# First counts a block later, x tiles loaded between operands, constants between skip tiles

### Which function is being tuned?

```python
def gnn(x, src, dst):
    q, k, v = heads(x @ Wq + bq), heads(x @ Wk + bk), heads(x @ Wv + bv)
    alpha = einsum('ehc,ehc->eh', q[dst], k[src]) / sqrt(512)
    attn = segment_softmax(alpha, dst)            # duplicates of an edge count
    agg = segment_sum(attn[:, :, None] * v[src], dst).reshape(n, H * 512)
    x_attn = agg + x @ Wskip + bskip
    h = x_attn @ Wlin + blin + x_attn[:, :512]
    return gamma * (h - mean(h)) / sqrt(var(h) + 1e-5) + beta

x = x + gnn(layernorm(x), src, dst)
# the FFN reads two nibbles and three flags of layernorm(x), computes one of
# three MLPs (160 wide), rounds its output and adds two one-hots of 16 columns
x = x + ffn(layernorm(x))
```

### What does the change do?

The counts of block (1, 0) move behind block (1, 1). SyncE issues the first x load before it waits for the product stores, and waits for three of them instead of four before the second. Skip tiles 0 and 1 are split in halves, with the constants and broadcasts between them; the two banks of the skip tiles are exchanged, and the first score tile waits for nine emptied skip tiles instead of ten. In the tail, GpSimd computes the factors of the last tile ahead of the gate of the tile before it; the gate and the bias are separate functions with scratch of their own for each parity.

```diff
--- before.py
+++ after.py
@@ -273,6 +273,7 @@
         feats = put("feats", [P, 3, ROW_FEAT], F32R)
         z_low = [put(f"z_low{i}", [P, Z_LOW], F32) for i in range(2)]
         junk = put("junk", [P, D], BF16)
+        flag_pool = put("flag_pool", [P, 4], F32)
         hot_pool = put("hot_pool", [P, 32], F32)
         assert at[0] <= first_at + 2 * 2 * PLANES * NP, at[0] - first_at
 
@@ -326,7 +327,8 @@
         s_w = [small[0:R, 72 + OPS * i:72 + OPS * i + OPS] for i in range(2)]
         s_gate = [small[0:R, 78 + i:79 + i] for i in range(2)]
         s_b2 = [small[0:R, 80 + i:81 + i] for i in range(2)]
-        s_act, s_flag, s_part = small[0:R, 82:83], small[0:R, 83:86], small[0:R, 86:89]
+        s_act, s_flag = [small[0:R, 82:83], flag_pool[0:R, 0:1]], [small[0:R, 83:86], flag_pool[0:R, 1:4]]
+        s_part = small[0:R, 86:89]
         s_sel, hot = [small[0:R, 90 + 2 * i:92 + 2 * i] for i in range(2)], small[0:R, 96:128]
 
 
@@ -409,6 +411,10 @@
         def raw(n):
 
             return early[n - 2] if n in (2, 3) else stage[n % 2]
+
+        def skip_bank(t):
+
+            return ps_r[0:R, 0, :] if t % 2 == 0 else ps_o[0:R, :]
 
         def half_cols(i):
 
@@ -489,11 +495,11 @@
             for n in (4, 5):
                 sp.wait_ge(first_lo, 2 * KC)
                 sp.dma_start(stage[n % 2][:], weights[n % 5][n // 5]).then_inc(stage_in[n % 2], 16)
-            for i in range(KC):
-                sp.wait_ge(prod_out[i], 16)
             full = R * (NT - 1)
             x_tiles = x[0:full, :].rearrange("(t p) n -> p t n", p=R)
             sp.dma_start(x_aside[:], x_tiles[:, 0:X_ASIDE, :]).then_inc(x_in, 16)
+            for i in range(KC - 1):
+                sp.wait_ge(prod_out[i], 16)
             sp.dma_start(acc[:, X_ASIDE:NT - 1, :], x_tiles[:, X_ASIDE:NT - 1, :]).then_inc(x_in, 16)
             sp.wait_ge(pads_ready, 1)
             sp.dma_start(acc[0:LAST_ROWS, NT - 1, :], x[full:N, :]).then_inc(x_in, 16)
@@ -655,24 +661,31 @@
 
             def choice(t):
 
-                z, w = z_low[t % 2], s_w[t % 2]
+                z, w, act_, flag = z_low[t % 2], s_w[t % 2], s_act[t % 2], s_flag[t % 2]
                 pool.wait_ge(z_low_ready, t + 1)
-                link(nc.gpsimd.tensor_scalar(s_flag, z[0:R, 1:4], 0.5, None, ALU.is_gt))
-                nc.gpsimd.tensor_copy(w[:, 0:1], s_flag[:, 0:1])
-                link(nc.gpsimd.tensor_scalar(s_act, s_flag[:, 0:1], -1.0, 1.0, ALU.mult, ALU.add))
-                link(nc.gpsimd.tensor_tensor(w[:, 1:2], s_act, s_flag[:, 1:2], ALU.mult))
-                nc.gpsimd.tensor_tensor(w[:, 2:3], s_act, w[:, 1:2], ALU.subtract).then_inc(choice_ready, 1)
+                link(nc.gpsimd.tensor_scalar(flag, z[0:R, 1:4], 0.5, None, ALU.is_gt))
+                nc.gpsimd.tensor_copy(w[:, 0:1], flag[:, 0:1])
+                link(nc.gpsimd.tensor_scalar(act_, flag[:, 0:1], -1.0, 1.0, ALU.mult, ALU.add))
+                link(nc.gpsimd.tensor_tensor(w[:, 1:2], act_, flag[:, 1:2], ALU.mult))
+                nc.gpsimd.tensor_tensor(w[:, 2:3], act_, w[:, 1:2], ALU.subtract).then_inc(choice_ready, 1)
+
+            def chosen_bias(t):
+
+                pool.wait_ge(choice_ready, t + 1)
+                link(nc.gpsimd.tensor_tensor(s_part, s_w[t % 2], b2_bc[0:R, :], ALU.mult))
+                nc.gpsimd.tensor_scalar(s_b2[t % 2], s_part[:, 0:1], s_part[:, 1:2], s_part[:, 2:3], ALU.add, ALU.add)
+
+            def chosen_gate(t):
+
+                w, gate, act_ = s_w[t % 2], s_gate[t % 2], s_act[t % 2]
+                nc.gpsimd.tensor_scalar(act_, s_flag[t % 2][:, 2:3], w[:, 2:3], w[:, 2:3], ALU.mult, ALU.subtract)
+                link(nc.gpsimd.tensor_scalar(gate, z_low[t % 2][0:R, 0:1], 0.5, 2.0, ALU.is_ge, ALU.mult))
+                nc.gpsimd.tensor_scalar(gate, act_, 1.0, gate, ALU.add, ALU.mult).then_inc(gate_ready, 1)
 
             def gates(t):
 
-                z, w, gate, b2 = z_low[t % 2], s_w[t % 2], s_gate[t % 2], s_b2[t % 2]
-                pool.wait_ge(choice_ready, t + 1)
-                nc.gpsimd.tensor_scalar(s_act, s_flag[:, 2:3], w[:, 2:3], w[:, 2:3], ALU.mult, ALU.subtract)
-                nc.gpsimd.tensor_scalar(gate, z[0:R, 0:1], 0.5, 2.0, ALU.is_ge, ALU.mult)
-                link(nc.gpsimd.tensor_tensor(s_part, w, b2_bc[0:R, :], ALU.mult))
-                nc.gpsimd.tensor_scalar(gate, s_act, 1.0, gate, ALU.add, ALU.mult)
-                nc.gpsimd.tensor_scalar(b2, s_part[:, 0:1], s_part[:, 1:2], s_part[:, 2:3], ALU.add,
-                                        ALU.add).then_inc(gate_ready, 1)
+                chosen_bias(t)
+                chosen_gate(t)
 
             def results(t):
 
@@ -722,9 +735,10 @@
             z_factors(NT - 2)
             h_factor(NT - 1)
             choice(NT - 2)
-            gates(NT - 2)
+            chosen_bias(NT - 2)
             z_factors(NT - 1)
             choice(NT - 1)
+            chosen_gate(NT - 2)
             gates(NT - 1)
             results(NT - 2)
 
@@ -1224,9 +1238,8 @@
             for t in range(NT):
 
                 dve.wait_ge(skip_done, t + 1)
-                bank = ps_o[0:R, :] if t % 2 == 0 else ps_r[0:R, 0, :]
                 nc.vector.scalar_tensor_tensor(out=acc[0:R, t, :], in0=vrow_bc[0:R, :], scalar=has[0:R, t:t + 1],
-                                               in1=bank, op0=ALU.mult, op1=ALU.add).then_inc(skip_free, 1)
+                                               in1=skip_bank(t), op0=ALU.mult, op1=ALU.add).then_inc(skip_free, 1)
                 dve.wait_ge(skip_free, t + 1)
                 nc.vector.tensor_tensor(acc[0:R, t, :], acc[0:R, t, :], srow_bc[0:R, :],
                                         ALU.add).then_inc(acc_ready, 1)
@@ -1529,8 +1542,9 @@
                     uv_parts(h, left, right)
                 if i == 0 and kind == K_PROD:
                     bias_rows(h, right)
-                if 0 < p <= NT:
-                    count_part(p - 1, i)
+                if 0 < p <= NT and (p, i) != (1, 0):
+                    for some in ((0, 1) if (p, i) == (1, 1) else (i,)):
+                        count_part(p - 1, some)
                 if p == 3 * H - 1 and i == 1:
                     cd_by_rows()
 
@@ -1644,6 +1658,20 @@
                                                       uv_rows[:, a, P * k:P * k + P], ident[0:2 * H, 0:2 * H])
                     ins.then_inc(uvT_done, 1)
 
+            def skip_part(t, some):
+
+                for k in some:
+                    if t == 0:
+                        pe.wait_ge(ksplit_ready, k + 1)
+                    ins = mm3(skip_bank(t), [xT[s][:, k, R * t:R * t + R] for s in range(2)],
+                              [prod[s][:, k, :] for s in range(2)], k == 0, k == KC - 1)
+                if KC - 1 in some:
+                    ins.then_inc(skip_done, 1)
+
+            pe.wait_ge(prod_free, 4 * (3 * H - 1) + 2)
+            pe.wait_ge(xt_free, NT)
+            skip_part(0, (0, 1))
+
             pe.wait_ge(cd_rows_saved, 1)
             for t in range(NT):
                 ins = nc.tensor.transpose(ps_s[0:R, 2 * H * t:2 * H * t + 2 * H], cd_rows[:, R * t:R * t + R],
@@ -1656,24 +1684,12 @@
             nc.tensor.matmul(ps_total, ones[0:R, 0:1], planesum[0:R].rearrange("p t b -> p (t b)"), start=True,
                              stop=True).then_inc(total_done, 1)
 
+            skip_part(0, (2, 3))
             pe.wait_ge(brow_saved, 1)
             nc.tensor.matmul(ps_bcast[0], sel[:, 0, :], rows, start=True, stop=True)
+            skip_part(1, (0, 1))
             nc.tensor.matmul(ps_bcast[1], sel[:, 1, :], rows, start=True, stop=True).then_inc(bcast_done, 1)
-
-            def skip_tile(t):
-                if t >= 2:
-                    pe.wait_ge(skip_free, t - 1)
-                o = ps_o[0:R, :] if t % 2 == 0 else ps_r[0:R, 0, :]
-                for k in range(KC):
-                    ins = mm3(o, [xT[s][:, k, R * t:R * t + R] for s in range(2)],
-                              [prod[s][:, k, :] for s in range(2)], k == 0, k == KC - 1)
-                ins.then_inc(skip_done, 1)
-
-
-            pe.wait_ge(prod_free, 12 * H)
-            pe.wait_ge(ksplit_ready, KC)
-            for t in range(2):
-                skip_tile(t)
+            skip_part(1, (2, 3))
             pe.wait_ge(total_ready, 1)
             missed = pe.value_load(total_i[0:1, 0:1], min_val=0, max_val=1)
             with pe.If(missed > 0):
@@ -1694,7 +1710,8 @@
                         step(t, False, False)
                     step(ET - 1, False, True)
             for t in range(2, NT):
-                skip_tile(t)
+                pe.wait_ge(skip_free, t - 1)
+                skip_part(t, range(KC))
 
             def score_side(h, local, g, part_, first=False):
 
@@ -1782,7 +1799,7 @@
                         ins.then_inc(out_ps, 1)
 
             pe.wait_ge(g_in, 16)
-            pe.wait_ge(skip_free, NT)
+            pe.wait_ge(skip_free, NT - 1)
             pe.wait_ge(brow_saved, 1)
```

### Where does the old version spend its time?

How to read it: one execution, slowest core, us unless ns; L and a number is a source line. 1 busy time by engine, 2 the same in 40 slices (tenths; PEclk the granted TensorE clock), 3 DMA queues, 4 the chain that set the end, 5 groups by cost and what they waited for, 6 DMA issues and landing times.

```text
span 1008.4 us, 13120 instructions
## 1 busy us (share of the span) xinstructions
PE 988.3 (98%) x4841; PEld 806.7 (80%) x4841; DVE 579.6 (57%) x1224; ACT 336.9 (33%) x530; POOL 105.6 (10%) x232
## 2 busy tenths in 40 slices
PE   8999999999999999999999999999999999999994
PEld 6767777678888888888888888888888888888883
DVE  6899997552355455226445542354555325788786
ACT  5355564202233233114222321232232213445353
POOL 2103101000000000000000000000000000345465
PEclk9999999999999999999999999999999999999997
DMA  7855554410152335104423430162334103543421
GB/s 289 321 188 193 225 188 184 156 49 1 42 198 54 105 81 170 43 1 120 146 79 91 156 98 1 26 200 67 105 79 162 52 1 81 154 124 100 142 82 39
DMA packets 43048, 115.82 MB, mean 115 GB/s; under 512 B 4960, under 2 KB 25306, under 8 KB 39660
## 3 DMA queue, kind: packets, MB, share of 16 engines
q1 hardware_dynamic: 38380, 98.20, 31.2%
q0 software_dynamic: 4608, 16.78, 4.2%
HBM read 70.07 MB, written 44.90 MB: 114 GB/s over the span
## 4 chain that ended last, share of the span: by engine, by line
PE 92%; DVE 3%; DMA 2%; issue 1%; ACT 1%; SPq 0%; DVEq 0%
PE ps_o L1500 9%; PE ps_o L1501 9%; PE ps_o L1502 9%; PE ps_r L1500 9%; PE ps_r L1501 9%; PE ps_r L1502 9%; PE ps_s L1501 9%; PE ps_s L1502 9%; PE ps_s L1500 9%; PE ps_t L1500 2%; PE ps_t L1501 2%; PE ps_t L1502 2%; DMA stage<-in_Wk 1%; PE ps_s L1578 1%; PE ps_s L1618 1%
## 5 line engine op out<-in xcount | busy, mean ns | idle before, releaser
L1501 PE MATMUL ps_s<-xT_lo,tT 128*128 128x512 f32 (+1 forms) x480 | 168.7, 351 | 0.0
L1502 PE MATMUL ps_s<-xT_hi,tT 128*128 128x512 f32 (+1 forms) x480 | 168.4, 351 | 0.0
L1500 PE MATMUL ps_s<-xT_hi,tT 128*128 128x512 f32 (+1 forms) x480 | 168.1, 350 | 0.0
L1500 PE MATMUL ps_o<-y,pT 128*128 128x512 f32 x380 | 148.6, 391 | 0.0
L1501 PE MATMUL ps_o<-y,pT 128*128 128x512 f32 x380 | 148.0, 389 | 0.0
L1502 PE MATMUL ps_o<-y,pT 128*128 128x512 f32 x380 | 148.0, 389 | 0.0
L867 ACT ACTIVATE prob<-prob,nbias 128x1250 f32<-128x1250 f32 x40 | 53.7, 1342 | 268.6 <-DVE nbias L1264 268.6
L1258 DVE CUSTOM_DVE_ANT_0 prob<-ps_s,maskb 128x1250 f32<-128x1250 f32 x40 | 58.2, 1456 | 128.5 <-issue 128.4
L1500 PEld LDWEIGHTS ps_s<-xT_hi,tT 128*128 128x128 f32 x480 | 90.6, 189 | 14.4 <-issue 0.4
L1501 PEld LDWEIGHTS ps_s<-xT_lo,tT 128*128 128x128 f32 x480 | 90.6, 189 | 14.0
L1502 PEld LDWEIGHTS ps_s<-xT_hi,tT 128*128 128x128 f32 x480 | 90.8, 189 | 12.6
(11 more groups left out here) (282 smaller groups left out, 1767.3 us busy)
## 6 DMA issues: line engine op xcount, KB each, us to landing
regrouped<-prob SPq DMA_DIRECT2D x156, 160.0 KB, 2.8
whole<-regrouped SPq DMA_DIRECT2D x39, 640.0 KB, 3.9
products<-prod_parts POOLq DMA_DIRECT2D x32, 512.0 KB, 3.6
gbuf<-products SPq DMA_DIRECT2D x4, 2048.0 KB, 8.2
mbuf<-products SPq DMA_DIRECT2D x4, 2048.0 KB, 9.0
stage<-in_Wskip SPq DMA_DIRECT2D x4, 1024.0 KB, 5.2
stage<-in_Wq SPq DMA_DIRECT2D x3, 1024.0 KB, 5.3
stage<-in_Wk SPq DMA_DIRECT2D x3, 1024.0 KB, 5.8
```

Of the source, the lines that this page charges most:

```text
L1500: nc.tensor.matmul(out_, a[0], b[0], start=start, stop=False)
L1501: nc.tensor.matmul(out_, a[0], b[1], start=False, stop=False)
L1502: return nc.tensor.matmul(out_, a[1], b[0], start=False, stop=stop)
```

### How fast was the old version?

| what | value |
|---|---|
| median of 3 runs | 1010.21 us (1009.58 to 1012.5) |
| profiled execution, its own time | 1010.38 us |
| its span in the trace | 1008.4 us |
| PE busy | 988.3 us (98%) |
| VectorE (DVE) busy | 579.6 us (57%) |
| ScalarE (ACT) busy | 336.9 us (33%) |
| GpSimd (POOL) busy | 105.6 us (10%) |
| chain that ended last | PE 92%, DVE 3%, DMA 2%, issue 1%, ACT 1% |

### What did the forecast say?

The prediction took TensorE to bound the kernel (98% of the span). It summed -3.6 -0.9 +2.7 +0.9 -0.3 us as -0.2, with perhaps another 1 us gained: likeliest 1009.0 us, range 1005.5 to 1011.8.

### Faster or slower?

New time over old: 0.9965, so close to no change.

The changed kernel took 1006.98 us (median of 11 executions, 1004.9 to 1008.97) against 1010.25 us before (11 executions). The ratio is 0.9965, 95% interval 0.9955 to 0.9976: 0.35% faster. The profiled execution took 1006.13 us; its span is 4.3 us shorter than before.

A forecast was written before the change was run, and what follows sets the result against it.

The forecast's parts named there:

- the small matmuls: Skip tiles and start: small matmuls hidden between skip operands, with a clean first wait, may give another 1 us.
- within 0.3%: Whole kernel: time changes by no more than 0.3% either way, chance 0.63; faster by more 0.28, slower by more 0.09.
- gives little: Start of the counting: moving the first count behind the next block alone brings little, as PE meets busy VectorE a block later.
- 3.6 us gained: Start of the counting: later first count and earlier x loads together, less a little lost later, gain 3.6 us.
- The start of the counting: First count moved behind the next block: taken to gain 0.6 to 1.4 us.
- The second stop and its half clock: Second one-hot wait and slow stretch behind it: go with earlier x loads, about 1.6 plus 1.7 us.
- A new stall of about 2.7 us: Skip tiles: later second broadcast makes VectorE free the first bank near 204.1, PE wants it at 201.4; costs about 2.7 us.
- Perhaps 1.7 us of half clock behind it.: Behind the new skip stall: perhaps 1.7 us lost to half clock, half of it counted, +0.9 us.
- The wait before the first score tile, 0.9 us: First score tile: PE's wait of 0.9 us goes, as it waits for one tile fewer.
- The tail, 0.3 us: Tail: Pool's factors of the last tile begin 0.9 us earlier, its tile 8 result later; about 0.3 us gained.

### Why was the prediction right, and which terms were off?

**Main cause.** The kernel got faster by 0.35% because the x loads hold up a weight load behind them by less. With the x loads alone moved the kernel took 0.9962 of its time (interval 0.9944 to 0.9981, 3.8 us less), and that load landed at 45.02 us instead of 47.83; the wait of TensorE for one-hots behind it, 1.61 us, was gone. (In that run's profile the stop ahead of it was missing too, because TensorE had been held up earlier; of its lead of 4.35 us at the last product 2.9 us belong to the load.) The 3.8 us are as much as the whole change gains (ratio 0.9965): what its other parts won, the interleaving of constants and skip tiles took. With the constants ahead of the skip tiles again, or with both broadcasts put together ahead of the second half of skip tile 0, the changed kernel's ratio goes from 0.9965 to 0.994. The intervals just overlap (0.9955 to 0.9976 against 0.9918 to 0.9961 and 0.992 to 0.9959); that the new wait of 2.47 us is missing in both profiles carries the reading. The order of these loads fits what the Trainium skill states (DMA: Bandwidth & Descriptors, Queues, rings and completion order): descriptors of one queue are consumed in ring order on each engine. The trace is in keeping with it, as the same 1 MB load took 12.63 us from issue to landing behind x and 10.60 us with x issued sooner. Whether the order or the shared bandwidth of the DMA engines delays the load, these runs don't separate.

**The forecast as a whole held,** in part by luck: 1009.0 us with a range of 1005.5 to 1011.8; measured 1006.98. Its sum is added up wrongly: the terms -3.6, -0.9, +2.7, +0.9 and -0.3 us give -1.2 and not -0.2, so with the further 1 us it should have read 1008.0 us. Its errors also offset each other in part: in the profiles the products gave 2.0 us more than forecast and 0.9 us of half clock didn't come, while the small matmuls, hoped to give part of 1 us, cost 0.8. The direction was left mostly to "within 0.3%" (0.63), and the ratio of 0.35% lies just outside it, with an interval of 0.24 to 0.45% that includes the bound.

**The later count by itself "gives little", since VectorE makes the one-hots without a break.** Right. With the later counts alone the ratio was 1.0007 (0.9987 to 1.0027); the second wait grew from 1.61 to 3.22 us, as VectorE still stood behind the weight load. What the two edits together make beyond the loads alone was not measured by itself.

**"3.6 us gained"** in the products. Too small: 5.6 us in the profiled executions. The start of the counting was put at 0.6 to 1.4 us; the block behind it began 2.45 us sooner, because PE's first stop shrank from 1.89 to 1.22 us and no half clock followed it (granted clock 1.00 where it had been 0.57). Where the second stop had been, 1.6 us of this were left (the count matmuls ahead of block (3, 0) began at 50.05 against 51.63 us); what took the rest was not followed. The second stop and its half clock, put at 3.3 us, gave 5.6 - 1.6 = 4.0 us.

**"A new stall of about 2.7 us"** at skip tile 2, as the second broadcast comes later. Right in cause and size: 2.47 us. From its first broadcast copy to the first emptied bank VectorE took 195.12 to 199.09 us, 3.97 us, the 3.95 us read from the trace of before; of these, 1.55 us are the gap before the first instruction behind a register load and a branch.

**"Perhaps 1.7 us of half clock behind it."** Not in the profiled execution: the granted clock stayed at 1.00 behind the stall, and half of that term, 0.9 us, had been counted as a cost. Other executions may differ: of the 11, six had a mean granted clock of 0.993 and spans of 1004.6 to 1007.0 us, four had 0.995 and 1002.9 to 1004.5 us. The profiled one is among the four and took 0.85 us less than the median; that is most of the difference between 4.3 us (profiled spans) and 3.3 us (medians). In which stretches the six lost their time can't be told, as they left no trace.

**"The small matmuls hidden between skip operands and a clean first wait may give another 1 us."** The first half was wrong in sign. From the last product to skip tile 2 PE took 9.01 us before and 12.31 after, 3.3 us more; without the 2.47 us of waiting, 0.8 us are left as a cost. Behind each change from a constant to skip operands, the first matmul takes some 0.34 us to the next one instead of 0.23; there are three such changes now instead of one, so this is only a part of the 0.8 us. The other half, the first wait, did shrink; its gain is in the 2.45 us above.

**The wait before the first score tile, 0.9 us:** gone, as forecast. **The tail, 0.3 us:** 0.4 us in the profile (3.90 us ahead at the output of tile 8, 4.3 at the end). The remaining 0.67 us came over the four heads, in steps of 0.26, 0.28 and 0.08 us from one head to the next. It need not belong to the change: in the profile with the later counts alone, where the heads and all between products and heads are as before, that stretch was 0.57 us shorter too. Its cause stays open.

### What carries over to other kernels?

A load that TensorE needs late can still be late because of a load that nobody needs yet: look at what was queued ahead of it, and move the ones without a consumer into stretches where the DMA share is low. Before small work is spread between large matmuls to hide it, follow what the last small result starts on another engine, and compare that chain with the time until its buffer is wanted: here 4.0 us on VectorE against 1.7 us of matmuls between the last broadcast and the wait. When a first stop is made smaller in front of a second one with another cause, expect the second to take back most of it: with the later counts alone it grew by 1.61 us, of 2.05 us won.

### What was not expected of the hardware?

The granted clock after a stop is not the same in every execution. In the kernel before, stops of 1.89 and 1.61 us, each followed by sparse count matmuls, were followed by 3.5 us near 0.55; in the changed kernel stops of 1.22 and 2.47 us were not followed by any. In three of the five profiles with the two broadcasts next to each other, the clock fell behind them without any wait of PE in the profile: with the x loads alone moved, and in the two runs that undid the interleaving or put the broadcasts together. Windows of the run with the x loads alone:

```profile
185.00:192.00 7.00, 7.00 (x36) 4.72 (x35) 5.85 (x15) 1.36 (x3) 0.00 (x0) 1.00 0.38 108
192.00:194.00 2.00, 2.00 (x8) 1.52 (x7) 1.29 (x3) 0.00 (x0) 0.00 (x0) 0.61 1.07 459
194.00:196.00 2.00, 2.00 (x7) 1.57 (x6) 0.17 (x1) 0.00 (x0) 0.00 (x0) 0.54 1.02 434
196.00:200.00 4.00, 4.00 (x19) 3.29 (x18) 2.47 (x4) 0.00 (x0) 0.00 (x0) 1.00 0.97 408
```

The kernel before, with the same constants, had 1.00 in that stretch of its profile, and so had the run with the later counts alone. A level near 0.5 is the lower one, 1.2 GHz: in the first slow stretch of the kernel before, the fp32 matmuls of 512 columns start 0.43 us apart (27.45 and 27.88 us) instead of 0.23 (31.94 and 32.17 us). Over 23 executions of the kernel before, the mean granted clock went from 0.985 to 0.994 and the span from 1012.4 to 1006.9 us (one execution at the first level, the mean of four at the second). A single profile thus shows one draw of these stretches, and gains that rest on them should be read from many executions. The Trainium skill (TensorE: Matmul & The Clock Gate, What's actually happening) says of the slow matmuls at a kernel's start that their number varies between runs of one kernel; here the same is seen in the middle of the kernel.
